# Four conditioned layers on eight cores: more PSUM banks for the chains, a split layout for layer 2, loads and angles moved, a new plan

## What was changed

- Bank of a stage: outside two spans of the plan, from chain 7's oT to job 8's first maximum and from chain 8's oT to the end, the chains have two banks as before. Inside them they take five in turn (the two spare ones, both st banks, the output bank), and the six residual sums of chains 7 and 8 ("KEPT") go by turns into two smax banks. The residual matmul is a stage of its own ("base") ahead of the oT or after the hT of its branch, not right ahead of the projection. In chains 7 and 8 each bank of "up" holds one hidden tile, not two.
- Layer 2's layout matmuls go part by part over all places, not place by place. The table load of exp comes after chain 7's last gelu of layer 1, not after its "mid".
- The DMAs of layer 0's q each wait only for the part that they move, have one semaphore for each half of the heads, and layers 2 and 3 are loaded behind them. cond, col, pos and sel come in one load of 240 bytes a partition; x is stored so that each partition's tokens are contiguous; the values' weights of layer 0 are a load of their own, and the row vectors' large part goes behind the modulation weights.
- Six VectorE steps of the angles become nine GpSimd steps. The idle matmuls read 128 columns twice, there are 22 ahead and not 28, and the others are elsewhere. All points of the plan are new.

```diff
+KEPT = (("out", 7, 1), ("down", 7, 1), ("out", 8, 2), ("down", 8, 2), ("ssm_out", 8, 3), ("down", 8, 3))
+KEPT_BANKS = ("smax0", "smax2")
+WINDOW_BANKS = ("spare0", "spare1", "st0", "st1", "o_acc")
...
-    7: [335, 341, 342, 349, 350, 352, 361, 396, 401, 407, 408, 311, 495],
-    8: [640, 744, 754, 778, 1103, 1127, 1159, 1219, 1298, 1360, 1376, 1395, 1429, 1481, 1489, 1500, 1634],
+    7: [365, 365, 373, 375, 385, 388, 388, 389, 392, 403, 415, 422, 447, 460, 430],
+    8: [816, 839, 841, 924, 928, 957, 965, 967, 980, 995, 1043, 1052, 1053, 1076, 1089, 1221, 1308, 1366, 1400],
...
-TICK_AT = [51, 88, 123, 156, 212, 230, 269, 296, 497]
+TICK_AT = [54, 93, 133, 174, 228, 242, 282, 309, 549]
...
-WARM = 28
+WARM = 22
...
     def put(point, *stage):
+        if stage[0] == "oT" and stage[1] in RESIDENT:
+            plan.setdefault(point, []).append(("base", *KEPT[2 * (stage[1] - 7)]))
         plan.setdefault(point, []).append(stage)
+        if stage[0] == "hT" and stage[1] in RESIDENT and stage[1:] != (7, 2, 0):
+            plan[point].append(("base", *KEPT[2 * (stage[2] - 1) + stage[3]]))
...
 def up_tiles(m, l):
-    return min(TT // CHAINS[m][1], HID_TILES[l] // 2)
+    return 1 if m in RESIDENT else min(TT // CHAINS[m][1], HID_TILES[l] // 2)
...
-SPARE = {s: n for n, s in enumerate(s for s in ORDER if s[0] in BANKED)}
+SPANS = [(ORDER.index(("oT", 7)) + 1, min(n for n, s in enumerate(ORDER) if s[:2] == ("max", 8))),
+         (ORDER.index(("oT", 8)) + 1, len(ORDER))]
+def find_homes():
+    homes, count, turn = {}, {}, {}
+    for n, s in enumerate(ORDER):
+        if s[0] in BANKED:
+            span = next((i for i, (a, b) in enumerate(SPANS) if a <= n < b), None)
+            if s in KEPT:
+                b = KEPT_BANKS[KEPT.index(s) % 2]
+            else:
+                banks = WINDOW_BANKS[:2] if span is None else WINDOW_BANKS
+                turn[span is None] = turn.get(span is None, -1) + 1
+                b = banks[turn[span is None] % len(banks)]
+            homes[s] = b, count.get(b, 0), n
+            count[b] = count.get(b, 0) + 1
+    return homes
...
-            sp.dma_start(cond[:, :], t_in["cond"]).then_inc(ld_cond, 16)
+            sp.dma_start(small[:, :], t_in["small"]).then_inc(ld_small, 16)
...
-            sp.dma_start(col[:, :], t_in["col_vecs"]).then_inc(ld_col, 16)
-            sp.dma_start(wqkv[0][:, :, :], t_in["wqkv0"].rearrange("p (c f) -> p c f", f=D)).then_inc(ld_qkv[0], 16)
-            sp.dma_start(pos[:, :].rearrange("p (t c) -> p t c", c=3),
-                         t_in["pos"].rearrange("(t p) c -> p t c", p=128)).then_inc(ld_pos, 16)
+            qkv0 = t_in["wqkv0"].rearrange("p (c f) -> p c f", f=D)
+            sp.dma_start(wqkv[0][:, 0:2, :], qkv0[:, 0:2, :]).then_inc(ld_qkv[0], 16)
             sp.dma_start(row[:, QKW0:], ...).then_inc(ld_qk_row, 16)
             sp.dma_start(wada[0][:, 2:6, :], ada0[:, 2:6, :]).then_inc(ld_ada[0], 16)
+            for l in range(1, LAYERS):
+                sp.dma_start(wada[l][:, :, :], t_in[f"wada{l}"].rearrange("p (c f) -> p c f", f=D)).then_inc(ld_ada[l], 16)
+            sp.dma_start(wqkv[0][:, 2:3, :], qkv0[:, 2:3, :]).then_inc(ld_wv0, 16)
             sp.dma_start(row[:, 0:QKW0], ...).then_inc(ld_row, 16)
...
                     if s == FIRST_LAY:
                         sp.wait_ge(blank, 1)
-                        sp.wait_ge(lo_ready, SPLITS[(m, l)] + 1)
-                    for slot in range(3 * k, 3 * k + 3):
+                    for slot in LAY_SLOTS[k]:
+                        sp.wait_ge((hi_ready, mid_ready, lo_ready)[Q_SLOTS[slot]], SPLITS[(m, l)] + 1)
                         r = HD * (SLOT0[e] + slot)
                         sp.dma_start(qx[0][r:r + HD, :, 128:N],
-                                     parts[1][HALF * e:HALF * e + HALF, Q_SLOTS[slot], 128:N]).then_inc(laid, 16)
+                                     parts[1][HALF * e:HALF * e + HALF, Q_SLOTS[slot], 128:N]).then_inc(laid[e], 16)
+                    if s == LAST_LAY:
+                        for l in range(2, LAYERS):
+                            load_layer(l)
...
+            def whole_turns():   # GpSimd; each step waits for the one before
+                pool.wait_ge(ld_small, 16)
+                link(pool.tensor_scalar(turns[:, :], pos[:, :], 0.15915494309189535, None, ALU.mult))
...
-                    if m == LAST_KV_CHAIN:
-                        table("exp_and_others")
...
+                    if (m, l, u) == (LAST_KV_CHAIN, 1, HID_TILES[1] - 1):
+                        table("exp_and_others")
...
+                elif s[0] == "base":
+                    residual(s[1:], int(s[1] == "down"))
...
-                    residual(s, 0)
+                    if s not in KEPT:
+                        residual(s, 0)
...
-                    for a, p in enumerate(range(places.start, places.stop)):
-                        for part in range(PARTS):
...
+                    steps = [(a, p, part) for a, p in enumerate(range(places.start, places.stop)) for part in range(PARTS)]
+                    if l == 2:
+                        steps.sort(key=lambda step: step[2])
+                    for a, p, part in steps:
...
```

More of the change, by code:

```diff
@@ L74 @@
 COL_VECS = HB0 + 11
+COND0, POS0, SEL0 = COL_VECS, COL_VECS + 1, COL_VECS + 1 + 3 * TT
+SMALL = SEL0 + TT
 MAX_BANKS = 3
@@ L182 @@
 O_COPIES = {(j, p): n for n, (j, p) in enumerate((j, p) for j in range(len(JOBS)) for p in range(len(o_parts(j))))}
-FOLD_LAG = [3, 3, 4, 3, 17, 10, 2, 3, 2, 2, 6]
+FOLD_LAG = [7, 6, 9, 1, 46, 27, 2, 7, 0, 4, 170]
 REP_AT = {
[L187 to L192, removed]
+    2: [190, 191, 190, 190, 200, 196, 200, 204],
+    3: [230, 234, 243, 234],
+    4: [257, 257, 279, 276],
+    5: [375],
+    6: [452],
+    7: [459, 457, 532],
@@ L193 @@
 }
 LAY_AT = {
-    1: [-60, 17, -131, -135],
+    1: [-162, -17, -59, -81],
 }
-LAY_DMAS = 2 * len(Q_SLOTS)
+LAY_DMAS = len(Q_SLOTS)
+LAY_SLOTS = ((1, 3, 5), (2, 4, 0))
 REP_START = {
-    ('k', 0): 22, ('q', 0): 23, ('k', 1): 22, ('k', 2): 23, ('k', 3): 35, ('q', 1): 28, ('k', 4): 46, ('k', 5): 39,
-    ('k', 6): 44, ('k', 7): 43,
+    ('k', 0): 28, ('q', 0): 29, ('k', 1): 27, ('k', 2): 29, ('k', 3): 34, ('q', 1): 40, ('k', 4): 31, ('k', 5): 37,
+    ('k', 6): 37, ('k', 7): 42,
 }
-WARM = 28
+WARM = 22
@@ L208 @@
 HEAT = {
[L209 to L213, removed]
+    ('rope', 0): 8, ('hT', 3, 1, 0): 2, ('qk_rows', 0): 10, ('mods', 3): 6, ('norm', 8, 3, 0): 13, ('max', 8, 11): 4,
@@ L214 @@
+    ('max', 8, 4): 3, ('fold', 3, 0): 5, ('hT', 1, 0, 0): 4, ('oT', 8): 5, ('max', 7, 12): 1, ('max', 5, 4): 3,
+    ('mid', 1, 0): 8, ('norm', 2, 1, 0): 5, ('norm', 7, 2, 0): 7, ('max_rows', 5, 0): 2, ('mid', 7, 2): 5, ('up', 6, 1, 0): 1,
+    ('max', 8, 10): 4, ('fold', 8, 1): 3, ('up', 5, 1, 0): 1, ('out', 4, 0): 4, ('oT', 7): 2, ('ssm_out', 8, 3): 6,
+    ('v', 7, 2): 1, ('split', 0, 0): 2, ('norm', 8, 2, 1): 4, ('rep', 0, 0, 'k', 0): 1, ('mods', 0): 2, ('up', 5, 1, 1): 2,
 }
 START_AT = [
-    (('condition',), 0), (('stats', 0), 0), (('stats', 1), 0), (('norm', 0, 0, 0), 0), (('hT', 0, 0, 0), 0),
@@ L218 @@
[L218 to L226, removed]
+    (('condition',), 0), (('stats', 0), 0), (('stats', 1), 0), (('norm', 0, 0, 0), 0), (('hT', 0, 0, 0), 2),
@@ new lines @@
+    (('norm', 1, 0, 0), 0), (('turns',), 0), (('angles',), 5), (('modcol',), 0), (('hT', 1, 0, 0), 2), (('build', 'k', 0), 16),
+    (('qk_rows', 0), 2), (('qk_weight', 0), 6), (('sines',), 5), (('build', 'k', 1), 3), (('qk_rows', 1), 5),
+    (('gates', 0), 11), (('qk_sum', 0), 11), (('rope', 0), 9), (('build', 'k', 2), 18), (('qk_weight', 1), 11),
+    (('qk_sum', 1), 11), (('mods', 0), 5), (('mods', 1), 7), (('rope', 1), 11), (('qk_rms',), 11), (('build', 'q', 0), 6),
+    (('gates', 1), 16), (('build', 'q', 1), 16), (('build', 'q', 2), 3), (('edge',), 2), (('qk_unit', 0), 17),
@@ L227 @@
+    (('turn', 1), 12), (('qk_unit', 1), 17), (('split', 0, 0), 19), (('gate', 0), 25), (('split', 1, 0), 19),
+    (('mods', 2), 12), (('mid', 0, 0), 19), (('mods', 3), 11), (('mid', 1, 0), 22), (('gate', 1), 31), (('evacuate',), 33),
+    (('v', 0, 0), 54), (('exp_table',), 15), (('zeros', 1), 3), (('gated', 0), 63), (('bias', 0, 0, 0), 107),
+    (('bias', 1, 0, 0), 87), (('gated', 1), 110), (('gated', 2), 125), (('gated', 3), 176),
 ]
@@ L342, with uses_until @@
           "ssm_out", "down")
-SPARE = {s: n for n, s in enumerate(s for s in ORDER if s[0] in BANKED)}
+SPANS = [(ORDER.index(("oT", 7)) + 1, min(n for n, s in enumerate(ORDER) if s[:2] == ("max", 8))),
[14 more added lines that the diff above has]
+    return homes
+HOMES = find_homes()
+def uses_until(name, n):
+    return sum(b == name and at < n for b, _, at in HOMES.values())
 LAST_REP = {s[1]: s for s in ORDER if s[0] == "rep"}
-FIRST_LAY = next(s for s in ORDER if s[0] == "lay")
+FIRST_LAY, *_, LAST_LAY = [s for s in ORDER if s[0] == "lay"]
 def order(name):
@@ L381 @@
```

(112 more changed lines are left out.)

47 lines of the change are left out of this document (18 added, 29 removed), and 28 rows, old and new, of tables (CHAIN_AT, MAX_AT).

## What the kernel has to compute

```python
x, cond, pos  # (2, 512, 128), (2, 128), (2, 512, 3), float32
# layer 0: rmsnorm + modulate(cond), 16 heads of 8, q and k rmsnorm, 3-axis rope, softmax attention,
#          gated residual; then rmsnorm + modulate, SwiGLU (341 hidden), gated residual
# layer 1: layernorm + modulate(silu(cond)), causal attention, 16 heads; MLP 128 -> 512 -> 128 with gelu
# layer 2: layernorm + modulate, grouped attention (16 query heads, 4 key/value heads); MLP 512, gelu
# layer 3: layernorm + modulate, a 128 -> 128 -> 128 branch with gelu; MLP 128 -> 256 -> 128, tanh gelu
# every branch: x = x + gate * (branch(x)); gate, shift and scale are cond @ ada_w + ada_b
```

## The kernel as it stood

| | |
|---|---|
| time, median of 3 runs | 214.45 us (214.21 to 220.17) |
| profiled execution, its own time | 213.8 us |
| its span, slowest of 8 cores | 212.0 us (cores 209.0 to 212.0) |
| PE busy | 187.9 us, 89% |
| DVE busy | 146.2 us, 69% |
| ACT busy | 142.0 us, 67% |
| POOL busy | 46.3 us, 22% |
| granted TensorE clock, cores | 0.984 to 1.0 |

### Profiler output for the unedited kernel

One profiled execution on the slowest core, in us unless ns is written; L12 is line 12 of the kernel. 1 busy time (PEld: TensorE's weight loads), 2 busy tenths in 40 slices (PEclk: granted clock), 3 DMA queues, 4 the chain that ended last, 5 costly groups with the idle time before them and its releaser, 6 DMA issues. The chain is left out here.

```text
span 212.0 us, 6156 instructions; the slowest of 8 cores (209.0 to 212.0 us)
## 1 busy us (share of the span) xinstructions
PE 187.9 (89%) x2325; PEld 125.2 (59%) x2325; DVE 146.2 (69%) x466; ACT 142.0 (67%) x285; POOL 46.3 (22%) x97
## 2 busy tenths in 40 slices
PE   7767998999999999999989999998987768897764
PEld 5657733755666667567658576665756645444543
DVE  3779588699979967437889889974454558932231
ACT  5777766677877857784574876869974463896231
POOL 6247005709200101200133140240341200000120
PEclk9999999699999999999999999999999999999999
DMA  3799931000000000000000000000000000000000
GB/s 83 55 329 275 309 94 45 2 3 1 4 4 3 1 4 6 1 3 0 0 3 5 1 4 3 5 4 0 4 3 0 0 0 3 3 3 0 0 3 12
DMA packets 7227, 6.77 MB, mean 32 GB/s; under 512 B 1737, under 2 KB 6174, under 8 KB 7198
## 3 DMA queue, kind: packets, MB, share of 16 engines
q1 hardware_dynamic: 7198, 6.38, 11.5%
HBM read 5.67 MB, written 0.07 MB: 27 GB/s over the span
## 5 line engine op out<-in xcount | busy, mean ns | idle before, releaser
L838 ACT ACTIVATE probs<-st 128x512 f32<-128x512 f32 x120 | 65.1, 596 | 10.6 <-PE st L1413 8.5
L1140 DVE TENSOR_REDUCE nmax<-smax 128x1 f32<-128x512 f32 x80 | 50.4, 683 | 7.7 <-PE smax L1371 7.5
L1371 PE MATMUL smax<-kx,qx 64*128 64x512 bf16 (+3 forms) x144 | 39.6, 353 | 2.8 <-DMA qx<-parts 1.0
L1438 PE MATMUL o_acc<-probs,vx 128*9 128x128 f32 x864 | 34.1, 274 | 0.0
L1137 DVE CUSTOM_DVE_ANT_0 seen<-smax,causal 128x256 f32<-128x256 f32 (+3 forms) x64 | 28.5, 486 | 4.1 <-PE smax L1371 3.6
L1413 PE MATMUL st<-qx,kx 64*128 64x128 bf16 x416 | 30.9, 219 | 0.3
L1413 PEld LDWEIGHTS st<-qx,kx 64*128 64x128 bf16 x416 | 21.1, 95 | 5.7 <-ACT probs L838 2.0
L1438 PEld LDWEIGHTS o_acc<-probs,vx 128*9 128x9 f32 x864 | 18.0, 89 | 9.0 <-issue 4.1
L1371 PEld LDWEIGHTS smax<-kx,qx 64*128 64x128 bf16 x144 | 10.7, 93 | 19.7 <-issue 5.7
L779 POOL TENSOR_TENSOR rstd<-ve,minus_half 128x2 f32<-128x2 f32 (+1 forms) x12 | 7.6, 630 | 56.8 <-DVE ve L1054 33.0
L908 ACT ACTIVATE kx<-spare,edge 128x512 bf16<-128x512 f32 (+1 forms) x19 | 12.5, 666 | 6.4 <-PE spare L1561 6.1
(11 more groups left out here) (166 smaller groups left out, 305.1 us busy)
## 6 DMA issues: line engine op xcount, KB each, us to landing
wada<-in_wada SPq DMA_DIRECT2D x3, 384.0 KB, 10.8
row<-in_row_vecs SPq DMA_DIRECT2D x1, 896.0 KB, 10.3
wqkv<-in_wqkv SPq DMA_DIRECT2D x3, 192.0 KB, 10.5
qx<-parts SPq DMA_DIRECT2D x12, 48.0 KB
wup<-in_wup SPq DMA_DIRECT2D x2, 256.0 KB, 6.4
wdown<-in_wdown SPq DMA_DIRECT2D x2, 256.0 KB, 9.1
wup<-in_wup SPq DMA_DIRECT2D x1, 341.0 KB
x<-in_x SPq DMA_DIRECT2D x2, 128.0 KB, 3.1
```

The lines of the kernel that those rows point to most:

```text
L838: nc.scalar.activation(probs[:, v % PROB_SLOTS, :], st[v % ST_BANKS][:, :], ACT.Exp, scale=SCALE).then_inc(exp_done, 1)
L1140: nc.vector.tensor_reduce(found, smax[i % MAX_BANKS][:, 0:w], AX.X, ALU.max, negate=True).then_inc(smax_free, 1)
L1371: mm(smax[i % MAX_BANKS][:, 0:n], qx[l % 2][rows_, h % PLACES, q_slice(j)], kx[l % 2][rows_, k_place(l, h), 0:n], start=True, stop=True).t ...
L1438: last = mm(o_bank(j, p)[VW * r:VW * r + HD + 1, 128 * g:128 * g + 128], vx[l % 2][:, H * kt + R * g + r, :], probs[:, v % PROB_SLOTS, 128 ...
```

## A guess before measuring

No single bound: VectorE's row maxima in layer 0's middle, one serial chain at the head, chain 7 and tail. 214.45 - 1.5 - 2.0 - 1.1 = 209.85 us, less 0.3 for the middle: 209.5 us, range 205.5 to 213.0.

## Measured

Faster: a run takes 2.8% less time than it did.

The changed kernel takes 208.91 us (208.44 to 209.3) against 215.27 us for the kernel before, measured beside it; the ratio is 0.9719, 95% interval 0.9655 to 0.9783. It is faster, by about 6 us; the two profiled executions took 213.8 and 208.7 us. One of the four executions of the kernel before ran in a slower state (220.17 us); it counts in the 215.27 and not in the ratio.

What follows compares the result with a forecast made beforehand.

Steps and rivals of the forecast that it cites:

- chain 7's term: Around chain 7: 2.0 us gained by one hidden tile per bank, the moved table load and ordering by part.
- The head's: Head of the kernel: 1.5 us gained from an earlier load, angle steps off VectorE and layout transfers that wait less.
- the tail's: Tail: 1.1 us gained, 0.7 in layer 2 and 0.3 in layer 3; separate residual banks give almost nothing.
- the middle: Middle: the new order is worth some tenths either way, put at 0.3 us faster.
- the earlier load of q and k's norm weights: Head: the first weighting's 0.90 us wait for a load shrinks; with the angle steps, 0.9 to 1.3 us gained.
- six angle steps taken from VectorE: Head: six of ten angle steps leave VectorE before the weighting; with the earlier load, 0.9 to 1.3 us gained.
- the layout transfers: Head: the 1.04 us wait at 35.51 should mostly go, some of it hidden behind maxima.
- VectorE's full queue: Middle of layer 0: VectorE busy 19.18 of 20 us with row maxima, so its queue is full.
- the way to the other side: Layers 0 and 1 lose some 3 us in the middle and the clock falls: about 215.5 us; slower has chance 0.06.
- The first part: Chain 7, first up matmul to statistics: 1.4 us gained by earlier gelu and down matmuls following gelu by gelu.
- The second part: Chain 7: moving the table load gives 0.4 us, ordering the layout by part 0.2.
- The 0.3 us for layer 3: Tail, layer 3: the same split to one hidden tile per bank gives 0.3 us.

## Looking back

### Why the prediction was right in the sum and wrong in its terms

The prediction was 209.5 us and the kernel takes 208.9 us. Its terms were gains of 1.5 us in the head, 0.3 in the middle, 2.0 around chain 7 and 1.1 in the tail; the slowest cores of the two profiled executions give 3.6, a loss of 1.0, 2.1 and 0.3. Only chain 7's term holds. The head's was 2.1 us too small, the tail's 0.8 too large, and the middle went the other way, 1.3 us from what was forecast. That these errors cancel is luck.

**Main cause.** The span of the slowest core fell by 5.0 us (212.0 to 207.0): 3.6 in the head (to the copy of job 0's output), 2.1 in chain 7's window (from job 7's last output copy to job 8's first maximum), 0.3 in the tail, with 1.0 lost in the middle (jobs 1 to 7). On the slowest core most of the head's gain is one wait that is gone, and a fall of the clock behind it. Before, TensorE waited in job 0, on every core, for the transfers that lay out layer 0's q: 0.66 to 1.50 us, 1.04 on the slowest. Right behind the wait the granted clock of three cores, the slowest among them, fell to 0.50. The kernel after has neither. Nor has the new code under the old order of stages, where job 0 takes 22.63 us from its first maximum to its copy on all eight cores. Before, it took 23.27 to 24.97 us: on the five cores whose clock stayed, that is 22.63 and the core's own wait, to 0.03 us, and on the other three 1.3 us more. So the wait and the clock are 2.3 us of the slowest core's 3.6. The new order of stages takes another 0.3 from job 0 (22.34), and the last 1.0 lies ahead of the first maximum.

**The new code and the new order of stages need each other.** With the old order of stages in the new code the kernel took 214.3 us, no gain: TensorE waited 1.7 to 3.1 us for VectorE ahead of q and k's transposes, and the granted clock fell to 0.50 on all eight cores. With 16 idle matmuls more in that wait the clock held on seven, the median head went from 51.7 to 48.9 us, and the kernel took 211.9. With the old load order in the new order of stages it took 216.9 us: TensorE waited up to 3.2 us for modulation weights, and the clock fell on seven cores. The head of the kernel before is 50.6 us by the median and that of the kernel after 47.2, so 1.7 us of the 3.4 are the new code's, once the clock is held, and 1.7 the new order's.

**Head, predicted 1.5 us, measured 3.6 on the slowest cores and 3.4 by the median.** The prediction gave 0.9 to 1.3 us to the earlier load of q and k's norm weights together with six angle steps taken from VectorE, and the rest to the layout transfers, whose wait of 1.04 us was to go for the most part, some of it hidden behind maxima. The step that failed is the price of that wait: nothing of it was hidden, and on the slowest core it was worth 1.3 us of slow clock on top. The angles and the load gave less than their part. With the angles put back on VectorE the first maximum moved by 0.17 us. With the old order of stages and the clock held the weighting started only 0.4 us earlier than before (11.8 against 12.2, medians): the wait for the load was gone, but ScalarE had the layout weights to build ahead of the squares. The new order puts the squares first, and the weighting comes at 10.2.

Two runs show that wait gone, in different ways. In the new code with the old order of stages and the clock held, the transfers start 4.44 us ahead of the first maximum (medians), where they started 2.27 us ahead before. In the new kernel with the transfers put back as they were they start 2.45 us ahead, hardly more than before, and yet nothing waits for them and nothing is lost: the new order does without the earlier start. What spares it the wait was not tried.

The slowest core gained less ahead of the first maximum (27.34 to 26.35) than the median core (26.64 to 24.82). On three cores of the kernel after, the slowest among them, the matmuls for q and k that the squares wait for took longer, on two of them at a granted clock that fell to 0.50 between 8 and 13 us. These matmuls on the slowest core and on one whose clock stayed, then a stretch of each, with the clock third from the end:

```profile
8.74 1.94 PE L1608 MATMUL spare<-wqkv,hT 128*128 128x128 f32 x8 [1.03 <-ACT hT L1008]
...
8.31 1.13 PE L1608 MATMUL spare<-wqkv,hT 128*128 128x128 f32 x8 [0.53 <-ACT hT L1008]
```

```profile
8.00:12.00 4.00, 3.26 (x16) 2.79 (x17) 2.11 (x9) 1.86 (x6) 1.59 (x9) 0.61 0.94 319
...
8.00:12.00 4.00, 3.69 (x33) 3.37 (x33) 3.35 (x10) 2.57 (x9) 1.96 (x11) 1.00 0.98 308
```

The fall in job 0 of the kernel before could be read in its page, in the eighth of 40 slices:

```profile
PEclk9999999699999999999999999999999999999999
```

The slowest core in stretches of its trace, with the granted clock third from the end; the wait ends at 35.51 us:

```profile
30.00:34.00 4.00, 4.00 (x22) 1.39 (x20) 3.90 (x13) 2.56 (x5) 0.00 (x0) 1.00 0.30 81
34.00:38.00 4.00, 2.96 (x25) 2.02 (x23) 3.23 (x7) 2.44 (x5) 2.82 (x6) 0.89 0.07 18
38.00:42.00 4.00, 4.00 (x46) 2.69 (x46) 2.34 (x5) 2.34 (x5) 3.67 (x9) 0.69 0.01 2
```

No run took the wait away and left all else, so that it brought the fall is not shown: five cores waited too, one of them 1.50 us, and kept their clock. But no core of any other kernel here, none of which has the wait, fell in job 0. The Trainium skill, "TensorE: Matmul & The Clock Gate", section "Part 1: The HAM clock gate", says that TensorE has two clock levels, 1.2 and 2.4 GHz, and that an idle stretch returns it to the lower. The traces agree: 0.50 and 1.00 in the rows, and with the old order of stages in the new code 1.70 against 0.95 us for the same eight matmuls.

**Middle, predicted 0.3 us faster, measured 1.0 slower.** Jobs 1 to 7 took 105.69 us before and with the old plan in the new code, and 106.7 in every kernel with the new plan, on all cores. So the loss is that of the new order of stages alone. The stage from job 2's copy to job 3's grew most (20.81 to 23.56 us), and the one from job 4's to job 5's gives 1.6 back. The prediction took VectorE's full queue for the bound here. Over jobs 1 to 7 it is TensorE that is nearly full, 101.9 of 105.7 us before and 103.1 of 106.7 after, and VectorE is busy for 81.2 and 83.2:

```profile
52.31:158.00 105.69, 101.94 (x1503) 68.03 (x1501) 81.23 (x294) 78.30 (x162) 20.34 (x35) 1.00 0.01 3
...
48.70:155.38 106.68, 103.13 (x1511) 68.61 (x1509) 83.19 (x297) 77.90 (x162) 20.99 (x36) 1.00 0.01 3
```

The traces have 19 idle matmuls in the middle before (3.08 us) and 25 after (4.24 us), which is about as much as TensorE's busy time grew. They are the nearest candidate, but no run took them out, so the cause of the loss stays open. The prediction had named a slower middle as the way to the other side, by a maximum placed behind a chain step that is not ready; the loss is a third of the size it gave, and no row shows that mechanism.

**Chain 7, predicted 2.0 us, measured 2.1.** The first part was 1.4 us from layer 1's up matmul to the statistics, for one hidden tile a bank and for down matmuls with no residual sum or layout ahead of them. It came out at 1.3 (3.53 to 2.21 us). With two hidden tiles a bank again the window grew by 0.45, so the split is a third of it. Under the old order of stages the new code takes 2.75 us here, so 0.8 is the code's and 0.5 the new order's. The second part was 0.6 us for the table load and the layout by parts. From ScalarE's copy of the last split to the first maximum it is 3.70 us, where it was 4.67: 0.4 by the code under the old order (4.26) and 0.6 by the new order. There the table load now runs beside the statistics at 163.18, and the layout has five banks. Elsewhere the window lost 0.2. In sum the code gives 1.4 us of it (17.73 to 16.36) and the new order 0.7 (16.36 to 15.66). How the five banks, the order by parts and the table load share what is left of the code's part was only read, not tried.

**Tail, predicted 1.1 us, measured 0.26 on the slowest core.** Layer 2's MLP gave 0.62 us from up matmul to statistics, near the 0.7 that was predicted. The 0.3 us for layer 3 failed on a reading of the code: with two hidden tiles in all, its banks held one tile each before as well. And the clock fell between 200 and 204 us on all cores, where before it had on one; the prediction's tail had no term for it. On the slowest core the last down matmuls took 1.19 us where they had taken 0.61. With ten more idle matmuls in layer 3 no core fell there, though two fell a few us earlier. On the core where it fell last the tail was 15.55 us, a gain of 0.78. Whether the residual matmuls in banks of their own gave anything was not tried.

### What to carry to other kernels

Read the granted clock core by core before costing any wait: where the slowest core's clock falls behind a wait, the wait may be worth itself and the slow matmuls after it (here 1.0 and 1.3 us). An order of loads and an order of stages are one design: here either of them without the other gave no gain at all (214.3 and 216.9 us against 208.9). For a kernel that is the same on all cores, take a few events as stage marks and compare them on every core: in these kernels what was equal to 0.03 us was the schedule, and what spread was loads and clock.

### What the runs showed of the hardware that was not expected

The clock fell in or behind fairly short waits of TensorE: 1.70 to 3.06 us on the eight cores of the new code with the old order of stages, and 2.35 to 3.22 us on six cores of the new kernel with the old load order (on a seventh behind 1.07 us, its clock having been at 0.50 shortly before). It stayed behind 1.55 us on the eighth core of that kernel, and behind 1.09 us ahead of q and k's transposes in the kernel before. The length alone does not tell: in the kernel before, a wait of 1.76 us for modulation weights was followed by a fall on one core (0.58 from 14 to 16 us), and one of 1.67 us at the same place on another was not. In the tail the clock fell at different moments on the cores of one execution, and elsewhere when idle matmuls were added; the kernel after has tails of 15.55 to 16.40 us.

The granted clock of the rows does not show every slow stretch. In the kernel after, four transposes took 1.09 us on one core and 0.64 on another, both at a granted clock of 1.00; the first is the third of the cores that start the weighting late (11.14 us), and its matmuls for q and k took 1.84 us against 1.13. TensorE's timeline on each:

```profile
6.85 1.09 PE L1591 MATMUL spare<-ident,xn 128*128 128x128 f32 x4
```

```profile
6.71 0.64 PE L1591 MATMUL spare<-ident,xn 128*128 128x128 f32 x4
```
